# Attention on TensorE: the transposes of the normalised output are issued behind the first four probability transposes

### What does this kernel compute?

```python
# x: (4, 1024, 256), ctx: (4, 77, 256), 16 heads of 16
q = layernorm(x) @ Wq.T + bq
k = ctx @ Wk.T + bk
v = ctx @ Wv.T + bv
...
scores = jnp.einsum('bhqd,bhkd->bhqk', q, k)      # second layer: masked
attn = jax.nn.softmax(scores, axis=-1)
vals = jnp.einsum('bhqk,bhkd->bhqd', attn, v)
x = x + vals.transpose(0, 2, 1, 3).reshape(B, S, D) @ Wo.T + bo
```

### What does the change do?

The two transposes of `on` (`attended`) are issued behind the first group of probability transposes, not in front of it. In a step with no probability group they stay where they were. Their waits move with them; ScalarE's and VectorE's programs stay as they are, so ScalarE still copies the transposed output before it takes the first exponential.

```diff
@@ -778,7 +778,7 @@
                         wait(pe, xhat_ready, t + 1)
                         wait(pe, q_low, t)
                         transpose_pair(psQ, xhat[:, v, :], xT_mm)
-                    if valid(i - 2) and i != T:
+                    if valid(i - 2) and not valid(i - 1):
                         attended(i - 2, u)
                     if valid(i - 1):
                         t = i - 1
@@ -794,6 +794,8 @@
                                                          shifted[:, v, c * P:(c + 1) * P], ident[:])
                             mm.then_inc(prob_mm, 1)
                             if n == 0:
+                                if valid(i - 2) and i != T:
+                                    attended(i - 2, u)
                                 queries(i + 1, v)
                             if n == 1 and valid(i - 2) and i != T:
                                 projected(i - 2, u)
```

### Where does the old version spend its time?

The page is one execution under the profiler, slowest core; times in us unless marked ns, Lnnn a source line. Parts: engine busy times, 40 slices in busy tenths (PEclk is TensorE's granted clock), DMA queues, the critical chain, the costliest instruction groups (busy, mean ns, idle before and its releaser), DMA issues. The chain is left out here.

```text
span 1006.5 us, 20339 instructions
## 1 busy us (share of the span) xinstructions
PE 927.3 (92%) x7332; PEld 817.8 (81%) x7332; DVE 832.3 (83%) x2172; ACT 486.8 (48%) x1019; POOL 466.7 (46%) x663
## 2 busy tenths in 40 slices
PE   6899999998599999998899999999868999999997
PEld 4798998997488888887689898989756888888885
DVE  5899999995599999986789888988468889889874
ACT  2643443442288888886344343433244444444442
POOL 2233333330376666664223323333046777777662
PEclk9999999998699999999899999999869999999999
DMA  9020000000000000000100000000000000000000
GB/s 349 19 96 2 2 2 2 1 2 1 1 1 2 1 1 1 1 1 4 49 2 2 2 2 2 2 1 2 1 1 1 22 22 1 21 22 22 22 21 22
DMA packets 6083, 18.32 MB, mean 18 GB/s; under 512 B 864, under 2 KB 2784, under 8 KB 5472
## 3 DMA queue, kind: packets, MB, share of 16 engines
q1 hardware_dynamic: 5264, 16.52, 4.3%
q10 hardware_dynamic: 720, 0.50, 0.2%
HBM read 12.83 MB, written 4.19 MB: 17 GB/s over the span
## 5 line engine op out<-in xcount | busy, mean ns | idle before, releaser
L815 PE MATMUL a_psO<-vblk,a_prob 128*128 128x51 f32 (+1 forms) x1280 | 151.9, 275 | 0.0
L815 PEld LDWEIGHTS a_psO<-vblk,a_prob 128*128 128x128 f32 x1280 | 151.6, 196 | 0.0
L1408 PE MATMUL f_psGU<-wgu,f_xTs 128*128 128x512 f32 (+1 forms) x576 | 141.7, 391 | 3.9 <-ACT f_silu L1360 2.6
L504 DVE TENSOR_REDUCE a_mx<-a_psS 128x4 f32<-128x308 f32 x256 | 115.0, 470 | 18.1 <-PE a_psS L737 16.5
L676 ACT COPY a_xTs<-a_psQ 128x256 f32<-128x256 f32 x64 | 23.9, 373 | 205.5 <-PE a_psQ L746 205.5
L687 ACT ACTIVATE a_prob<-a_psT 128x512 f32<-128x512 f32 (+1 forms) x192 | 101.1, 526 | 44.1 <-PE a_psT L793 42.7
L1408 PEld LDWEIGHTS f_psGU<-wgu,f_xTs 128*128 128x128 f32 x576 | 104.0, 193 | 19.6 <-DVE f_xTs L1172 4.6
L793 PE MATMUL a_psT<-ident,a_shifted 128*128 128x128 f32 x640 | 106.8, 282 | 12.4 <-ACT a_prob L687 9.5
L512 DVE TENSOR_TENSOR a_shifted<-a_psS,a_mx 128x308 f32<-128x308 f32 x256 | 114.4, 467 | 0.0
L1034 PEld LDWEIGHTS s_psY<-w,s_hid 128*128 128x128 f32 x768 | 99.4, 188 | 16.6 <-POOL s_hid L952 12.3
L1034 PE MATMUL s_psY<-w,s_hid 128*128 128x256 f32 x768 | 104.0, 284 | 5.7 <-POOL s_hid L952 5.0
(11 more groups left out here) (158 smaller groups left out, 1916.0 us busy)
## 6 DMA issues: line engine op xcount, KB each, us to landing
out_x<-x SPq DMA_DIRECT2D x8, 512.0 KB, 2.6
x<-in_x SPq DMA_DIRECT2D x3, 1024.0 KB, 12.1
w<-in_w SPq DMA_DIRECT2D x1, 2304.0 KB, 9.6
w<-in_w SPq DMA_DIRECT2D x2, 1024.0 KB, 16.9
a_mask<-in_mask SPq DMA_DIRECT2D x4, 308.0 KB, 4.0
wat<-in_att SPq DMA_DIRECT2D x1, 1024.0 KB, 20.7
x<-in_x SPq DMA_DIRECT2D x1, 768.0 KB, 8.3
wat<-in_att SPq DMA_DIRECT2D x2, 256.0 KB, 5.0
```

The lines of the kernel that those rows point to most:

```text
L504: nc.vector.tensor_reduce(mx[:, u, j * BH:(j + 1) * BH], psS[j][:, 0:BH * KV].rearrange("p (h k) -> p h k", k=KV), AX.X, ALU.max).then_inc ...
L815: mm = nc.tensor.matmul(psO[:, CH[c] * VW:(CH[c] + n) * VW], prob[:, v, c * P:(c + 1) * P], vblk[:, t // R, c * NJ * VW:(c * NJ + n) * VW] ...
L1408: mm = nc.tensor.matmul(psGU[:, n0:n1], xTs[:, u, a, k * P:(k + 1) * P], wgu[:, b, k, n0:n1], start=(n == 0), stop=(n == len(TERMS) - 1))
```

### How long did it take before?

| what | value |
|---|---|
| time, median of 3 runs (lowest to highest) | 1014.23 us (1012.83 to 1015.88) |
| profiled execution: its time, its span | 1008.32 us, 1006.5 us |
| TensorE busy | 927.3 us (92%) |
| VectorE busy | 832.3 us (83%) |
| ScalarE busy | 486.8 us (48%) |
| GpSimd busy | 466.7 us (46%) |
| TensorE busy from 20 to 245 us (first attention) | 212.38 of 225 us, granted clock 0.99 |

### What was expected?

The prediction took the attentions to be bound by TensorE's loop with ScalarE, begun by the output copy. +11 us in the second attention and +5 us in the first made +16 us: 1030 us, range 1020 to 1037.

### What happened to the run time?

The kernel now needs 0.71% more time.

The changed kernel takes 1020.28 us (median of 9, 1015.80 to 1026.27), the kernel before in the same series 1013.90 us (1011.00 to 1015.88). The ratio is 1.0071 with a 95% interval of 1.0047 to 1.0094: slower by 5 to 9.5 us, about 7. In a second series the ratio was 1.0092 (1.0061 to 1.0122). The profiled execution took 1020.28 us with a span of 1018.5 us (before: 1008.32 and 1006.5), so the two spans differ by more than the medians do.

The account below looks back on a forecast made before the run.

Parts of the forecast that it names:

- The main cause: Both attentions: first group's loads (0.47 us) ahead of the output transposes delay output copy, first exponential and second group; +16 us.
- 0.37 us for a step of the second attention: Second attention: the third group and all behind it come some 0.37 us later in each of 30 steps, +11 us.
- the output copy, not the first group, sets when the first exponential starts: Step shown: ScalarE takes output copy, then first exponential, which starts as the copy ends, at 664.74; so the copy starts the loop.
- 0.43 in the prediction: Step shown: the output copy comes about 0.43 us later, and with it the first exponential and the second group.
- take back 0.06 us: ScalarE's query copies, until then kept waiting by the products, take back a little of the delay: 0.06 us.
- 0.25 us for a pair of neighbouring steps: First attention: +0.25 us for each of 12 pairs of steps, as VectorE is delayed less than TensorE.
- 0.36 us for each other step: First attention: +0.36 us for each of 6 steps outside the pairs; with the pairs +5 us.
- The way to the other side: First attention: with slack in ScalarE's loop, filled waits (0.50 us in 12 steps) are pure gain, about 1008 us; faster: chance 0.08.

Follow-up runs that it names:

- control: The changed kernel's source with the condition of the new place never true, so every engine runs the instructions of the kernel before: ratio 1.0008 (0.9985 to 1.0030).

### Why was the prediction wrong?

The direction was right: the kernel became slower. The size was not: +16 us were forecast, to 1030 us, and +5 to +9.5 us measured, to 1020 us, at the lower edge of the range.

**The main cause is the one that was named.** TensorE transposes the normalised output behind the first probability group; ScalarE, whose order did not change, therefore copies that output later, takes the first exponential later, and the second group waits for it. Shown: in 26 steady steps of the second attention the waits for the exponential grew from 6.7 to 9.5 us, and a step from 7.16 to 7.29 us. With TensorE's new order kept and only ScalarE's copy put behind the exponential, the step was 7.16 us again. (The kernel as a whole was then still some 5 us slower than before. In its trace some 3 us of that lie in the first attention, where the later copy delays VectorE; the rest was not traced.) The steady steps of both attentions make 4.3 of the 7 us; with the change from step 6 of each attention on alone the kernel was 3.6 us slower (1.1 to 6.2).

**The step that failed is a term of the sum: 0.37 us for a step of the second attention.** It measured 0.13 to 0.14 us, for two reasons.

- The prediction said that the output copy, not the first group, sets when the first exponential starts, because before the change the exponential began as the copy ended (664.36 + 0.38, and 664.74). But the first group's transposes ended at that moment as well (664.11 + 0.60 = 664.71), and it was those that the exponential was waiting for: with the copy put behind it, it still began 0.04 us after their end (662.28, and 661.64 + 0.60). A copy alone holds it for less: in the changed kernel the copy starts at 666.80, lasts 0.37 us, and the exponential starts 0.27 us after the copy's start. The Trainium skill says in "ScalarE: Activation LUTs", section "What ACT_TABLE_LOAD costs", that ACTIVATE instructions that follow each other overlap by about 93 ns; the trace agrees, with 0.10 us between this copy and the exponential, and 0.11 us between the query copies and the second exponential before the change (665.71 + 0.63, and 666.23). So the copy had 0.11 us to spare before the change, and as it came 0.39 us later (0.43 in the prediction) it moved the exponential by 0.28 us only.
- The prediction let ScalarE's query copies take back 0.06 us. They and the second group took back 0.14 us. Before, the query copies stood between the first and the second exponential with a wait of 0.37 us for the query products; the second exponential began at 666.23, 0.12 us after the second group's transposes had ended (665.51 + 0.60). Afterwards the query copies start 0.09 us behind the first exponential (667.07 + 0.60, and 667.76), and the second one begins 0.03 us after its transposes (667.72 + 0.66, and 668.41). That gives back 0.09 us. The transposes themselves now begin with their first load, which lies in the wait, where they began 0.11 us behind it, and last 0.06 us longer: that gives back 0.05 us. Of the 0.28 us, 0.13 to 0.14 us are left.

**The first attention was too dear by more.** 0.25 us for a pair of neighbouring steps and 0.36 us for each other step were forecast, 5 us in all. A pair lost 0.05 us: the step without a wait went from 6.62 to 6.75 us, and the one that waits for VectorE from 7.03 to 6.95 us. The prediction expected little to be won in the waiting step, as the copy and the first exponential still hang on VectorE's output. But there, too, the first exponential had been waiting for the first group's transposes (162.66 + 0.60, and 163.29), which now run before the output comes. Counted from the loads of the output's transposes it starts 0.17 us sooner, and the third group 0.24 us sooner, with the query copies free of their wait of 0.30 us for the products. The output itself came 0.16 us later in the step (0.70 and 0.86 us after its first row), so that 0.08 us were won. 24 steady steps lost 0.7 us.

**What the prediction did not have: the first steps.** With the change in steps 2 to 5 of each attention alone the kernel was 3.2 us slower (1.1 to 5.5), more than the 0.6 us that the steady rate gives for those steps. There TensorE waits up to 1.89 us (1.50 before), and the granted clock falls to half for some microseconds in some of the traces, with either order. The mean granted clock of the executions was lower with the new order in these steps (0.961, and 0.964 before), and not with the new order in the later steps alone (0.965), so that about half of the 3.2 us may be the clock, by an estimate from these runs. Whether the longer waits bring the falls stays open: two of the four traces with the wait of about 1.89 us fell behind it and none of the three with 1.50 us, but with the change in the two steps with the longest waits alone the kernel took the time of before (ratio 1.0003, 0.9984 to 1.0021).

The way to the other side, that the filled waits would be pure gain, did not come: in the first attention 3.4 us of waiting for VectorE went, and 3.7 us of waiting for the exponential came.

### What carries over to other kernels?

Before work on one engine is moved into a gap, ask in which order the engine that reads the results takes them: here ScalarE wanted the copy's data before the exponential's, and TensorE now makes them in the opposite order, which cost more than the filled gap gave. When two things that an instruction needs end within 0.03 us of each other, the one that ends last in the timeline need not be the one that holds it: here the copy's record ended last, but the exponential could have started 0.10 us before that end and was held by the transposes. So look for a step where one of the two stands alone, and take the delay from there. Follow a delay through every station to the end of the step before it is multiplied by the number of steps: 0.39 us at the first station was 0.13 us at the last.

### What did the runs show of the hardware that was not expected?

The granted clock of TensorE in the first steps of an attention differs between traces of the same instructions: the kernel before took 32.71 us for the first steps of the second attention, and its control, with the same program, 35.40 us, with stretches at 0.50 where the other had 1.00. With single traces, 3 us of such a difference must not be put down to a change; the steady parts agreed within 0.1 us between these two (163.99 and 164.05, 186.16 and 186.11 us).
